# Squares of two score chunks moved from VectorE to ScalarE, and one VectorE pass for the heads' scales

## The chip, the core and the metric

The kernel runs on one core of one Trainium2 chip. The metric is the device time of one execution in microseconds (us). The core has four compute engines that run beside each other and meet at semaphores: TensorE (PE, with its weight loads as PEld), VectorE (DVE), ScalarE (ACT) and GpSimd (POOL); SyncE (SP) issues most of the DMA transfers. Each engine takes its instructions strictly in the order in which they are written, so an instruction that waits holds up all that stand behind it on its engine.

## The reference

The input is 4096 tokens of 128 features (16 sequences of 256). An attention layer with 16 heads of 8 features comes first, then a mixture of eight experts. The change touches only the attention's scores:

```
qn = q / |q| * s            kn = k / |k| * s            (per head, D = 8)
q_hyp, k_hyp = expmap0(qn), expmap0(kn)
inner = -q_hyp[0] * k_hyp[0] + sum(q_hyp[1:] * k_hyp[1:])
dist = arccosh(max(-inner, 1 + 1e-6))
scores_hyper = -(dist * dist) / curv_k                  (curv_k per head)
scores = (1 - alpha) * (q.k / sqrt(D)) + alpha * scores_hyper   (alpha per token and head)
attn = softmax(causal(scores)) * spike_mask ;  y = attn @ v
x = x + layernorm(y @ Wout + bout) ;  then layernorm, argmax routing, one expert of eight, layernorm
```

The kernel takes arccosh as ln(sqrt(z/2 + 1) + sqrt(z/2)) twice over, so each score needs two square roots, their sum, a logarithm, and the logarithm's square times a scale that belongs to the query's row and the head (`-4 * alpha / curv_k`, kept in `acb`).

## The kernel before

Queries lie on the 128 partitions. A batch is one sequence: two row tiles of 128 queries (tt = 0 and 1). Row tile 0 sees 128 keys, row tile 1 sees 256. The scores of one batch lie in six chunks of 128x1024 numbers in `za[:, par, c, :]` (`CHUNKS`, line 52). Chunks 0 and 1 belong to the first row tile: each has eight heads of 128 columns. Chunks 2 to 5 belong to the second: four heads of 256 columns each.

There are 16 batches. The attention runs as a software pipeline over steps s = 0 to 16 (`steps`, each engine's own `step`), written out by hand per engine. In step s the kernel builds the logarithms of batch s, finishes the scores of batch b = s - 1, and multiplies the probabilities of batches s - 1 and s - 2 with the values. Step 16 is the drain, in which the routing of the second layer also begins. The names used below, with the lines of the profile:

- `floor` (DVE, L1732): takes a chunk of the product out of PSUM into `zb`. ScalarE then takes two square roots (L1442 into `za`, L1445 in `zb`), VectorE (L1772) or, for chunks 0 and 1, GpSimd (L702) adds them, and ScalarE takes the logarithm (`log`, L1388).
- `square` (DVE, L1754): one instruction for each head of a chunk, v * scale * v. It waits for `l_ok` (the chunk's logarithm) and raises `x_ok`.
- `score_of` (DVE, L1765): adds the other product from PSUM and takes each row's maximum into `mxs`. GpSimd splits the maxima into three bf16 terms (`split_max`, L688 to L698).
- `turn_max` (PE, L992) transposes the terms, `evac_max` (ACT, L1402) takes them out into `mrow`, and `turn` (PE, L1007 and L1012) writes the transposed scores less their maxima into the two banks of `tra`. `exps` (ACT, L1395, two instructions) turns those into probabilities, and `attend` (PE, L1034) multiplies them with the values into `yps`.
- `feature_y` (ACT, L1408) takes `yps` of batch s - 2 out into `ysb`, and `untangle` (PE, L1047) transposes it.

What sets the order around the change is this. On ScalarE a step is: table load, six pairs of square roots, table load, `evac_max` 0, `exps` 5 of batch s - 2, `log` 0, `evac_max` 1, `exps` 0, `log` 1, `feature_y`, `evac_max` 2, `exps` 1, `log` 2, and so on to `evac_max` 5. On VectorE it is: floors 0 and 1, `square` 0, floors 2 and 3, `square` 1, floors 4 and 5, scores 0 and 1, and then `square`, the sum of the roots and the score for each of chunks 2 to 5, with `normalise` ahead of the last score. On TensorE it is: the products of floors 2 and 3, `turn` 5 and `attend` 2 of batch s - 2, the products of floors 4 and 5, `attend` 3, the products of scores 0 and 1, `attend` 4, the product of score 2, `turn_max` 0, the product of score 3, `turn` 0, `turn_max` 1, `attend` 5, the product of score 4, `turn` 1, `untangle`, `turn_max` 2, `attend` 0 and `turn` 2 of batch s - 1, the product of score 5, `turn_max` 3, `attend` 1, `turn` 3, the product of the next floor 0, `turn_max` 4, `turn` 4, the product of the next floor 1, `turn_max` 5. `turn` c waits in its first half for the probabilities of the half two places earlier (`exp_ok`), since they come out of the same PSUM bank.

GpSimd waits for `x_ok` of chunk 0 before it splits the next operands and for that of chunk 1 before it adds the roots of chunks 0 and 1.

Of the kernel before, what the change touches and what calls it, by code (L numbers as in the profile page):

```python
# [17 lines left out]
ALU = mybir.AluOpType  # L18
ACT = mybir.ActivationFunctionType
# [7 lines left out]
P = 128  # L27
# [7 lines left out]
def sandwich(nc, x, w_all, b_all, wout, bout, thr, log_k, qk_scale, wr, w1, b1, wo, bo, gamma, beta, out):  # L35
    N, C = x.shape
    H = log_k.shape[1]
# [14 lines left out]
    CHUNKS = [(0, (0, 1), (0, 1, 2, 3)), (0, (2, 3), (0, 1, 2, 3)), (1, (0, 1), (0, 1)),  # L52
              (1, (2, 3), (0, 1)), (1, (0, 1), (2, 3)), (1, (2, 3), (2, 3))]
    NC_ = len(CHUNKS)
    HALVES = 2 * NC_
    ZP = 2
    ZV = NC_ - ZP
    YW = H // 2 * (D + 1)

    def heads_of(c):  # L60

        tt, rows, quads = CHUNKS[c]
        width = P * (tt + 1)
        got = []
        for bank, r in enumerate(rows):
            for n, g in enumerate(quads):
                got.append((4 * g + r, bank * 512 + n * width, width))
        return got

    ctx = ExitStack()  # L70
    with ctx:
# [6 lines left out]
        def sem(name):  # L78
            return ctx.enter_context(nc.semaphore(name))
# [11 lines left out]
        za = sb("za", [P, 2, NC_, CH])  # L91
# [10 lines left out]

        vone = sb("vone", [P, 2, TB, H, YW])
        vflat = vone[:, :, :, :, :].rearrange("p u t h w -> p u t (h w)")
        ysb = sb("ysb", [YW, 2 * TB * P])
        acb = sb("acb", [P, 2, TB * H])
# [196 lines left out]
        z_ok = sem("z_ok")  # L303
        zp_ok = sem("zp_ok")
        l_ok = sem("l_ok")
        x_ok = sem("x_ok")
        e_ps = sem("e_ps")
        sc_ok = sem("sc_ok")
# [236 lines left out]
        def _(pool):  # L545
# [158 lines left out]
            def tables():  # L704

                pool.wait_ge(z_ok, NB * ZV)
                pool.wait_ge(tokh_ok, NB)
# [109 lines left out]
            def step(s, par, has_prev=True, has_two=True, work=True, build=True):  # L817
# [24 lines left out]
                if build:  # L842
                    pool.wait_ge(z_ok, s * ZV + 1)
                    lower(s + 1, HYP, 2, 4)
                split_max(b, bpar, 2)
                if build:
                    pool.wait_ge(z_ok, s * ZV + 2)
                    upper(s + 1, EUC)
                split_max(b, bpar, 3)
                if build:  # L850
                    pool.wait_ge(z_ok, s * ZV + 3)
                    lower(s + 1, EUC, 0, 2)
                split_max(b, bpar, 4)
                if build:
                    pool.wait_ge(z_ok, s * ZV + 4)
                    lower(s + 1, EUC, 2, 4)
# [59 lines left out]
        def _(pe):  # L916
# [100 lines left out]
            def attend(b, par, c):  # L1017
# [6 lines left out]
                for j in range(2):  # L1024
# [3 lines left out]
                    for g in quads:  # L1028
# [3 lines left out]
                        for t in range(tt + 1):  # L1032
                            first = h * YW - place * (D + 1)
                            last = nc.tensor.matmul(  # L1034
                                yps[0:YW, col:col + P], vflat[:, par, t, first:first + YW],
                                weights_of(b, k)[:, n, :], start=(k == 0 and n == 0),
# [252 lines left out]
        def _(act):  # L1289
# [93 lines left out]
            def log(s, par, c):  # L1383
                if c < ZP:
                    act.wait_ge(zp_ok, s * ZP + c + 1)
                else:
                    act.wait_ge(z_ok, s * ZV + c - ZP + 1)
                nc.scalar.activation(za[:, par, c, :], za[:, par, c, :], ACT.Ln).then_inc(l_ok, 1)  # L1388

            def exps(b, c):  # L1390
                for j in range(2):
# [169 lines left out]
            g = TG - 1  # L1561
# [7 lines left out]
        def _(dve):  # L1569
            V = nc.vector  # L1570
# [175 lines left out]

            def square(b, par, c):

                tt = CHUNKS[c][0]
                dve.wait_ge(l_ok, b * NC_ + c + 1)  # L1750
                dve.wait_ge(v_ok, 2 * b + 1)
                for h, col, width in heads_of(c):
                    v = za[:, par, c, col:col + width]
                    last = V.scalar_tensor_tensor(v, v, acb[:, par, tt * H + h:tt * H + h + 1], v, ALU.mult, ALU.mult)  # L1754
                last.then_inc(x_ok, 1)
# [352 lines left out]
            g = TG - 1  # L2108
# [52 lines left out]
```

## Time and profile before

| | us |
|---|---|
| median of three runs | 854.27 |
| lowest and highest | 852.03 and 858.81 |
| the profiled execution's own time | 856.73 |
| its span, first to last instruction | 854.9 |

| engine | busy us | share of the span | instructions |
|---|---|---|---|
| DVE | 739.0 | 86% | 2393 |
| PE | 619.7 | 72% | 5248 |
| ACT | 594.2 | 70% | 908 |
| POOL | 585.7 | 69% | 1102 |

The share of busy time is a mean over stages with different limits. Which engine is waited for in a stage is read from the stretches and the timelines of that stage. The attention's steps s = 2 to 14 lie between 139.64 and 594.86 us of the span, counted from one table load at the head of ScalarE's step to the next; the drain follows at about 608 us and the expert layer from about 738 us. PEclk is the TensorE clock that was granted: 1.00 is 2.4 GHz and 0.50 is 1.2 GHz.

### The profile page before, as it was taken

The numbers are of one execution on the slowest core, as the hardware profiler recorded it, in microseconds if no ns is written. First come the engines' busy times: TensorE is split into PE (matmuls) and PEld (weight loads), VectorE is DVE, ScalarE is ACT, GpSimd is POOL, SyncE is SP. The second block draws the span as 40 slices with busy tenths as digits, with TensorE's granted clock in tenths as the row PEclk, the third lists the DMA queues.
The fourth block names the chain that finished last, engine by engine and source line by source line (L and its number), as shares of the span: only waits on it lengthen the run. The fifth ranks groups of instructions, "written<-read, shape, count | busy, mean of one in ns | idle before, by whom it ended". The sixth has DMA issues, their size and how long they took to land. (4 is left out here: it accounts for less than half of the span.)

```text
span 854.9 us, 17068 instructions
## 1 busy us (share of the span) xinstructions
PE 619.7 (72%) x5248; PEld 497.5 (58%) x5248; DVE 739.0 (86%) x2393; ACT 594.2 (70%) x908; POOL 585.7 (69%) x1102
## 2 busy tenths in 40 slices
PE   2761247878778789788798888879799852399960
PEld 1430035757566567676675666657678742399960
DVE  5769999988999999999999999899988875068882
ACT  3769738797887978978879788697755530167752
POOL 5597347867778778788787887865663577117775
PEclk9985559899999999999999999899899865599985
DMA  4022012112111121121121211204200024765610
GB/s 118 1 50 49 0 25 26 26 26 51 26 26 26 26 51 26 26 50 19 33 26 27 50 26 26 48 3 97 82 9 1 1 76 152 225 205 176 203 49 17
DMA packets 87272, 46.62 MB, mean 55 GB/s; under 512 B 70011, under 2 KB 78718, under 8 KB 87184
## 3 DMA queue, kind: packets, MB, share of 16 engines
q1 hardware_dynamic: 84368, 39.12, 20.1%
q0 software_dynamic: 2816, 6.43, 2.1%
q8 instruction: 42, 0.69, 0.3%
q14 instruction: 46, 0.38, 0.1%
HBM read 21.12 MB, written 8.16 MB: 34 GB/s over the span
## 5 line engine op out<-in xcount | busy, mean ns | idle before, releaser
L1754 DVE SCALAR_TENSOR_TENSOR za<-za,acb 128x256 f32<-128x256 f32 (+1 forms) x512 | 200.0, 454 | 1.9 <-POOL acb L661 1.9
L1765 DVE CUSTOM_DVE_ANT_0 za<-score,za 128x256 f32<-128x256 f32 (+1 forms) x512 | 148.0, 351 | 1.5 <-PE score L961 0.5
L953 PE MATMUL score<-opd 32*128 32x256 f16 (+1 forms) x1024 | 79.2, 253 | 87.0 <-DVE zb L1732 76.2
L1034 PE MATMUL yps<-pt,vone 128*72 128x128 f32 x1024 | 132.9, 286 | 0.0
L1732 DVE TENSOR_SCALAR zb<-score 128x1024 f32<-128x1024 f32 x96 | 113.5, 1214 | 17.4 <-PE score L953 17.2
L1034 PEld LDWEIGHTS yps<-pt,vone 128*72 128x72 f32 x1024 | 120.5, 151 | 8.5 <-issue 4.2
L1012 PE MATMUL tra<-ident,za 128*128 128x128 f32 x768 | 122.4, 284 | 0.0
L953 PEld LDWEIGHTS score<-opd 32*128 32x128 f16 x1024 | 30.2, 94 | 129.9 <-DVE zb L1732 101.8
L1007 PE MATMUL tra<-mrow,pick 128*128 128x256 bf16 (+1 forms) x512 | 77.0, 256 | 39.5 <-ACT pt L1395 15.0
L1442 ACT ACTIVATE za<-zb 128x1024 f32<-128x1024 f32 x96 | 100.2, 1044 | 6.5 <-DVE zb L1732 6.4
L1445 ACT ACTIVATE zb<-zb 128x1024 f32<-128x1024 f32 x96 | 101.5, 1057 | 3.0
L1388 ACT ACTIVATE za<-za 128x1024 f32<-128x1024 f32 x96 | 101.5, 1062 | 0.0
L702 POOL TENSOR_TENSOR za<-za,zb 128x1024 f32<-128x1024 f32 x32 | 75.2, 2371 | 35.1 <-DVE za L1754 33.9
L1402 ACT ACTIVATE mrow<-yps 12x128 bf16<-12x128 bf16 (+1 forms) x96 | 25.9, 270 | 100.0 <-PE yps L992 99.3
L1012 PEld LDWEIGHTS tra<-ident,za 128*128 128x128 f32 x768 | 92.0, 147 | 1.6
L652 POOL TENSOR_TENSOR stk<-vec,stk 128x256 f16<-128x256 f32 x128 | 86.3, 696 | 1.8
L1772 DVE TENSOR_TENSOR za<-za,zb 128x1024 f32<-128x1024 f32 x64 | 78.5, 1231 | 0.0
L1007 PEld LDWEIGHTS tra<-mrow,pick 128*128 128x128 bf16 x512 | 44.0, 102 | 51.0 <-issue 40.9
L1395 ACT ACTIVATE pt<-tra 128x512 f32<-128x512 f32 x128 | 69.8, 597 | 4.3 <-PE tra L1012 2.9
L645 POOL TENSOR_SCALAR stk<-vec 128x256 f16<-128x256 f32 x128 | 50.8, 424 | 27.2 <-DVE za L1754 26.6
L695 POOL TENSOR_TENSOR mrest<-mrest,mterm 128x4 f32<-128x4 f32 (+1 forms) x96 | 55.0, 573 | 7.7
L885 POOL DMA_INDIRECT out_x<-zb,za x40 | 42.5, 1063 | 13.7 <-issue 11.2
(267 smaller groups left out, 1334.9 us busy)
## 6 DMA issues: line engine op xcount, KB each, us to landing
za<-in_w SPq DMA_DIRECT2D x40, 256.0 KB, 3.1
za<-rows_d SPq DMA_DIRECT2D x40, 132.0 KB, 2.4
rows_d<-vec SPq DMA_DIRECT2D x9, 132.0 KB
out_x<-zb,za POOLq DMA_INDIRECT x40, 2.5
xin<-in_x SPq DMA_DIRECT2D x1, 512.0 KB, 5.2
opd<-stk SPq DMA_TRANSPOSE x32, 4.2
rows_d<-big,zb POOLq DMA_INDIRECT x32, 2.4
big<-in_wo SPq DMA_DIRECT2D x1, 256.0 KB
```

The lines of the kernel that those rows point to most:

```text
L652: last = nc.gpsimd.tensor_tensor(low, given, high, ALU.subtract)
L953: last = nc.tensor.matmul(bank2[:, col:col + width], opd[32 * r:32 * r + 32, par, kind, 0, tt, g, :], opd[32 * r:32 * r + 32, par, kind, 1 ...
L1007: nc.tensor.matmul(tra[j][:, n * width:(n + 1) * width].rearrange("p (t q) -> p t q", q=P), pick[nh][:, head:head + 1].broadcast_to([P, P] ...
L1012: last = nc.tensor.matmul(tra[j][:, n * P:(n + 1) * P], za[:, par, c, j * 512 + n * P:j * 512 + (n + 1) * P], ident[:, :], start=False, st ...
L1034: last = nc.tensor.matmul(yps[0:YW, col:col + P], vflat[:, par, t, first:first + YW], weights_of(b, k)[:, n, :], start=(k == 0 and n == 0) ...
L1388: nc.scalar.activation(za[:, par, c, :], za[:, par, c, :], ACT.Ln).then_inc(l_ok, 1)
L1442: nc.scalar.activation(za[:, par, c, :], zb[:, c, :], ACT.Sqrt, scale=0.5 / (HS * HS)).then_inc(s1_ok, 1)
L1445: nc.scalar.activation(zb[:, c, :], zb[:, c, :], ACT.Sqrt, bias=1.0, scale=0.5 / (HS * HS)).then_inc(s_ok, 1)
L1732: V.tensor_scalar(zb[:, c, :], bank2[:, :], M_MIN * HS * HS, -HS * HS, ALU.max, ALU.add).then_inc(w_ok, 1)
L1754: last = V.scalar_tensor_tensor(v, v, acb[:, par, tt * H + h:tt * H + h + 1], v, ALU.mult, ALU.mult)
L1765: last = V.tensor_tensor_reduce(out=v, in0=bank2[:, col:col + width], in1=v, scale=1.0, scalar=-3.0e38, op0=ALU.add, op1=ALU.max, accum_ou ...
L1772: V.tensor_tensor(za[:, par, c, :], za[:, par, c, :], zb[:, c, :], ALU.add).then_inc(z_ok, 1)
```

## The change

ScalarE takes, behind the logarithm of chunk 0 and of chunk 1, one `Square` of the chunk in place. It waits for its own logarithm by a new semaphore (`ln_ok`), and `l_ok` is now raised by the `Square`. VectorE's `square` of these two chunks becomes one multiplication of the whole chunk, 128x1024, by the scales, which are read with a step of zero over the 128 columns of a head. Chunks 2 to 5 are as before.

```diff
+    SQ = 2
...
+        ln_ok = sem("ln_ok")
...
-                nc.scalar.activation(za[:, par, c, :], za[:, par, c, :], ACT.Ln).then_inc(l_ok, 1)
+                v = za[:, par, c, :]
+                if c >= SQ:
+                    nc.scalar.activation(v, v, ACT.Ln).then_inc(l_ok, 1)
+                    return
+                nc.scalar.activation(v, v, ACT.Ln).then_inc(ln_ok, 1)
+                act.wait_ge(ln_ok, s * SQ + c + 1)
+                nc.scalar.activation(v, v, ACT.Square).then_inc(l_ok, 1)
...
-                tt = CHUNKS[c][0]
+                tt, rows, quads = CHUNKS[c]
                 dve.wait_ge(l_ok, b * NC_ + c + 1)
                 dve.wait_ge(v_ok, 2 * b + 1)
+                if c < SQ:
+                    n, width = len(quads), P * (tt + 1)
+                    v = za[:, par, c, :].rearrange("p (r g w) -> p r g w", r=2, w=width)
+                    a = acb[:, par, tt * H:(tt + 1) * H].rearrange("p (g r) -> p r g", r=4)
+                    a = a[:, rows[0]:rows[0] + 2, quads[0]:quads[0] + n]
+                    V.tensor_tensor(v, v, a.unsqueeze(3).broadcast_to([P, 2, n, width]), ALU.mult).then_inc(x_ok, 1)
+                    return
                 for h, col, width in heads_of(c):
```

How ScalarE's instructions stand in the middle of a step, from the table load behind the square roots to `evac_max` 2. `mrow` is written by `evac_max`, `za` by `log`, `ysb` by `feature_y`, and `pt` or `xin` hold the probabilities. Before:

```order
L1447 ACT_TABLE_LOAD
L1402 ACTIVATE mrow<-yps 24x128
L1395 ACTIVATE xin<-tra 128x512 x2
L1388 ACTIVATE za<-za 128x1024
L1402 ACTIVATE mrow<-yps 24x128
L1395 ACTIVATE pt<-tra 128x512 x2
L1388 ACTIVATE za<-za 128x1024
L1408 ACTIVATE ysb<-yps 72x512
L1402 ACTIVATE mrow<-yps 12x128
```

The same place with the change (L1394 is the logarithm, L1396 the square):

```order
L1455 ACT_TABLE_LOAD
L1410 ACTIVATE mrow<-yps 24x128
L1403 ACTIVATE xin<-tra 128x512 x2
L1394 ACTIVATE za<-za 128x1024
L1396 ACTIVATE za<-za 128x1024
L1410 ACTIVATE mrow<-yps 24x128
L1403 ACTIVATE pt<-tra 128x512 x2
L1394 ACTIVATE za<-za 128x1024
L1396 ACTIVATE za<-za 128x1024
L1416 ACTIVATE ysb<-yps 72x512
L1410 ACTIVATE mrow<-yps 12x128
```

One square now stands ahead of the second `mrow`, and the second one ahead of `ysb`; no table load has come in. VectorE's part of a step from floors 0 and 1 to floors 4 and 5, before:

```order
L1732 TENSOR_SCALAR zb<-score 128x1024 x2
L1754 SCALAR_TENSOR_TENSOR za<-za,acb 128x128 x8
L1732 TENSOR_SCALAR zb<-score 128x1024 x2
L1754 SCALAR_TENSOR_TENSOR za<-za,acb 128x128 x8
L1732 TENSOR_SCALAR zb<-score 128x1024 x2
```

And with the change:

```order
L1740 TENSOR_SCALAR zb<-score 128x1024 x2
L1765 TENSOR_TENSOR za<-za,acb 128x1024
L1740 TENSOR_SCALAR zb<-score 128x1024 x2
L1765 TENSOR_TENSOR za<-za,acb 128x1024
L1740 TENSOR_SCALAR zb<-score 128x1024 x2
```

Nothing changed its place among the others here: eight instructions became one, twice. The order on TensorE, GpSimd and SyncE is the same as before.

## Rows read from the trace of the kernel before

**Rows 1.** Stretches, one for each step of ScalarE, in the columns named:
```profile
core 0: us, PE busy (x) PEld busy (x) DVE busy (x) ACT busy (x) POOL busy (x), PEclk, DMA share, GB/s
212.65:246.85 34.20, 27.32 (x264) 21.49 (x262) 33.02 (x109) 28.88 (x39) 26.32 (x53) 1.00 0.17 32
315.26:349.46 34.20, 28.96 (x264) 23.02 (x262) 34.09 (x110) 28.88 (x39) 27.15 (x58) 0.95 0.16 31
486.58:522.34 35.76, 28.98 (x264) 22.82 (x262) 34.08 (x110) 29.00 (x39) 29.29 (x62) 0.95 0.17 32
522.34:559.29 36.95, 30.06 (x264) 23.97 (x262) 32.93 (x110) 29.00 (x39) 27.52 (x60) 0.91 0.16 29
559.29:594.86 35.57, 28.69 (x264) 22.59 (x262) 33.50 (x110) 28.88 (x39) 24.88 (x51) 0.95 0.18 34
```

**Rows 2.** Timeline of VectorE, the second floor of step 5:
```profile
245.20 1.23 DVE L1732 TENSOR_SCALAR zb<-score 128x1024 f32<-128x1024 f32 x1 [1.06 <-PE score L953]
```

**Rows 3.** Timeline of ScalarE, one step (start, us, what, [idle before]):
```profile
330.48 1.09 ACT L1395 ACTIVATE xin<-tra 128x512 f32<-128x512 f32 x2
332.91 0.27 ACT L1402 ACTIVATE mrow<-yps 24x128 bf16<-24x128 bf16 x1 [0.40 <-PE yps L992]
334.18 1.06 ACT L1388 ACTIVATE za<-za 128x1024 f32<-128x1024 f32 x1
335.12 0.59 ACT L1408 ACTIVATE ysb<-yps 72x512 f32<-72x512 f32 x1
344.90 0.27 ACT L1402 ACTIVATE mrow<-yps 12x128 bf16<-12x128 bf16 x1 [1.37 <-PE yps L992]
364.51 0.27 ACT L1402 ACTIVATE mrow<-yps 24x128 bf16<-24x128 bf16 x1
```

**Rows 4.** Timeline of TensorE in the same step:
```profile
331.23 0.38 PE L1007 MATMUL tra<-mrow,pick 128*128 128x128 bf16 x4 [0.44 <-ACT xin L1395]
336.59 0.42 PE L1047 MATMUL bld<-ident,ysb 72*128 72x72 f32 x4
344.65 0.22 PE L992 MATMUL yps<-identb,mterm 128*12 128x128 bf16 x1
```

**Rows 5.** Timeline of ScalarE, two square roots, the second behind the first:
```profile
316.55 1.06 ACT L1442 ACTIVATE za<-zb 128x1024 f32<-128x1024 f32 x1
317.64 1.06 ACT L1445 ACTIVATE zb<-zb 128x1024 f32<-128x1024 f32 x1
```

**Rows 6.** Groups of instructions with their shapes (busy us, mean ns):
```profile
L1321 ACT ACTIVATE za<-big 128x1024 f32<-128x1024 f32 x8 | 8.5, 1059 | 0.2
```

**Rows 7.** Timeline of VectorE, from `square` 0 to the next score:
```profile
314.74 3.13 DVE L1754 SCALAR_TENSOR_TENSOR za<-za,acb 128x128 f32<-128x128 f32 x8
317.80 2.34 DVE L1732 TENSOR_SCALAR zb<-score 128x1024 f32<-128x1024 f32 x2
320.06 2.59 DVE L1754 SCALAR_TENSOR_TENSOR za<-za,acb 128x128 f32<-128x128 f32 x8
322.57 2.35 DVE L1732 TENSOR_SCALAR zb<-score 128x1024 f32<-128x1024 f32 x2
329.93 1.22 DVE L1772 TENSOR_TENSOR za<-za,zb 128x1024 f32<-128x1024 f32 x1
331.06 0.42 DVE L1765 CUSTOM_DVE_ANT_0 za<-score,za 128x256 f32<-128x256 f32 x1
```

**Rows 8.** Timeline of GpSimd, one conversion beside VectorE's sum of 329.93:
```profile
329.85 1.35 POOL L693 CAST mterm<-mrest 128x8 bf16<-128x8 f32 x1 [0.17 <-POOL mrest L690]
```

**Rows 9.** Timeline of TensorE, `turn` 0 in step 14; and ScalarE's `ysb` in step 13:
```profile
575.26 0.58 PE L1007 MATMUL tra<-mrow,pick 128*128 128x128 bf16 x4 [2.37 <-ACT big L1395]
544.64 0.60 ACT L1408 ACTIVATE ysb<-yps 72x512 f32<-72x512 f32 x1 [1.03 <-PE yps L1034]
```

**Rows 10.** Stretches at `attend` 4 of step 7 and from `turn` 0 of step 14:
```profile
325.70:329.30 3.60, 3.60 (x20) 3.27 (x19) 3.60 (x29) 3.52 (x5) 3.08 (x7) 0.53 0.01 2
574.90:578.30 3.40, 3.04 (x18) 2.56 (x19) 3.40 (x11) 1.72 (x4) 2.92 (x7) 0.50 0.17 34
```

## The prediction

> **What bounds the kernel now.** I read four views. The table of engines says that VectorE is busiest, 86% of the span. The stretches, cut at ScalarE's table load at the head of each step, say whether that is the limit: the reader should compare the lengths with VectorE's busy time. Eight of the thirteen steps s = 2 to 14 last 34.20 to 34.38 us (two of them stand there), 273.9 us together or 34.24 in the mean; the other five last 35.50 to 37.51. VectorE is busy 33.02 us in the first row and 34.09 in the second, and both last 34.20 [rows 1]. A length that stays while VectorE's work moves by a microsecond is not set by VectorE. Its own timeline shows the wait: 1.06 us ahead of the second floor, for a product of TensorE [rows 2].
>
> The timelines of ScalarE and TensorE show what does set it, a ring through both. `exps` 5 starts at 330.48, and TensorE begins `turn` 0 at 331.23, some 0.15 us behind its first half [rows 3, 4]. From there to `turn_max` 4 at 344.65 TensorE works without a gap: `turn` 0, `turn_max` 1, `attend` 5, a product, `turn` 1, `untangle` at 336.59, `turn_max` 2 and so on [rows 4]. ScalarE takes that up at 344.90 and then has no gap through `exps` 3 and 4, two logarithms, the table load, twelve square roots and the table load, until the next step's first `mrow` at 364.51 [rows 3]. That is 34.2 us once round. Inside it ScalarE's middle part is slack: it waits 0.40 us ahead of the second `mrow`, its `ysb` ends at 335.71, and `untangle`, which needs it, comes only at 336.59 behind `turn` 1, so 0.73 us are left there beyond the 0.15 of the hand-over [rows 3, 4].
>
> **VectorE's side.** `square` 0 takes 3.06 us from its start to the next floor's, `square` 1 takes 2.51 [rows 7]. The new pass isn't in this trace. Its nearest row is the sum of two 128x1024 chunks in SBUF, 1.22 us long and 1.13 from its start to the next one's [rows 7]; the scales are read with a step of zero, which might make it slower, and were it as slow as the eight it replaces, nothing would be saved, so the price lies between 1.13 and 3.06 and I take 1.13, as size and operands are the same. That saves 1.93 and 1.38, together 3.31 us a step. All of it falls in front of waits: VectorE's floor for the next step waits for a product that the ring times. So I cost it at nothing in steps 2 to 15. What covers it is the ring; what is late next is VectorE's own wait of rows 2, which grows to about 4 us. In step 1, where no batch s - 2 is there and the ring is open, VectorE's saving can come out: between 0 and 3.3 us, I take 2. In the drain TensorE works through a list of its own, and I take 0 of at most 3.3.
>
> **GpSimd.** It sees `x_ok` sooner, which helps. But a sum of two SBUF chunks on VectorE stretches a small conversion beside it to 1.35 us [rows 8]. By this a new pass can hold GpSimd up by at most its 1.2 us. It starts the operands and the roots' sums up to 3.3 us sooner, so I cost this at nothing. The Trainium skill has the same as a rule ("SBUF — State Buffer", section "SBUF: two separate sides"): a VectorE instruction with two SBUF inputs and a GpSimd instruction lock each other out for their whole length. The trace agrees, by that row.
>
> **ScalarE's side.** A `Square` of 128x1024 already runs at the start of the kernel, 1059 ns each [rows 6]. One that must wait for the instruction ahead starts 1.09 us behind its start [rows 5]; what follows a logarithm without waiting starts 0.94 behind it (334.18 to 335.12) [rows 3]. So each square pushes what is behind it by 1.09. The first one stands ahead of the second `mrow`, which could have started at 332.40; it now starts at 333.49, 0.58 late. The second stands ahead of `ysb`: 335.12 + 0.58 + 1.09 = 336.79. It ends at 337.38, and `untangle` follows at 337.53 instead of 336.59. Everything on TensorE is in order behind it, so the ring is 0.94 us longer: 35.18 us with the clock as it is in these eight steps. No table load is added, as the order shows.
>
> **TensorE's clock.** That is not all, since TensorE now finishes its part ahead of `turn` 0 sooner, while `turn` 0 itself waits for ScalarE's fixed row of table loads and roots. Today it idles 0.44 us there in an ordinary step and 2.37 in step 14 [rows 4, 9]. From 574.90 on, with that gap just behind it, the granted clock is 0.50 (1.2 GHz) [rows 10], and this step takes 35.57 us, others of the kind 35.50 and 35.76, and 36.95 where it stays low for longer and even `ysb` waits 1.03 us for `attend` 5 [rows 1, 9]. The same drop at `attend` 4 [rows 10] costs an ordinary step nothing. With floors up to 3.3 us sooner I expect 3.5 to 4.5 us of idle time ahead of `turn` 0 in every step, and the low clock behind it in seven of eight. Such a step: `turn` 0 at half clock makes the second `mrow` 1.33 late (35.57 - 34.24), which hides the first square; the second still counts, so `ysb` starts at 332.91 + 1.33 + 2.21 + 1.09 = 337.54, and `untangle` at 338.28, 1.69 late: 35.93 us. In the long kind TensorE is 2.7 late and hides both squares: 36.95. Three short ones to one long, as today, give 36.2.
>
> **The sum.** Eight steps: seven at 36.2 and one at 35.18 is 288.6, less 273.9, makes +14.7. The five steps that are long already and step 15: short ones gain about 0.3 each, +1.2 in all. Step 1: -2. Together +13.9. The profiled execution took 856.73, 2.5 above the median of 854.27, so the forecast is 870.6 for one like it and 868 for the median.
>
> **Rivals.**
> *The ring grows but the clock holds* (0.15): 8 x 0.94 + 1.2 - 2 = +6.7, 861 us; with step 1 at -3.3 it is 859.6. For it: four steps in this trace (from 212.65) run at 1.00 throughout. Against it: the gap of 2.37 us is followed by the low clock.
> *The clock even recovers* (0.10): the long steps become 35.18 too. They are five, 181.3 us now, 175.9 then, so -5.4 - 1.2 against the former: about 854, no change.
> *VectorE was the limit after all* (0.08): this is faster. Place: floors to `square` 1 in each step; price 3.31 us; fourteen steps give -46 us, but ScalarE's 28.88 busy us and two squares leave no step below 31.1, so -42 us, 812. It decides if the gap of rows 2 is made up by VectorE's own lateness. For it: VectorE's 86%, and a step in which only 0.1 us of it is free [rows 1]. Against it: 1.06 us of waiting at an unchanged 34.20. A small part, 10 to 20 us, is likelier than all. The Trainium skill ("Perfetto Trace Analysis", section "Optimizing Scalar/DVE Operations") says that where VectorE is saturated, handing work to ScalarE may make sense, and that grouping into larger operations helps. By that rule this rival would be the forecast.
> *Worse than forecast* (0.12): the clock stays low up to `untangle` in every step, as in the step of 36.95. 8 x 2.71, 3 x 1.3 for the short ones of today, + 1.2 - 2 = +25, 879. Against it: one step in four of those with the gap does so now.
> The forecast itself has 0.55.
>
> **Range and chances.** The forecast's own range is 862 to 874 (the mix of short and long steps, step 1 between 0 and -3.3). For 8 in 10 I take 854 to 878: it holds the first rival and most of the second, and leaves out the third and the end of the last. A change of 1% (8.5 us) is about what can be told from none. Faster by more than that: 0.08. Within it, 845.7 to 862.8: the first two rivals and the low edge of the forecast, 0.27. Slower: 0.65.
>
> **What would show it.** In the changed profile: ScalarE's steps of 35.2 to 37 us, none of 34.2. VectorE's wait for TensorE ahead of the floors grown to some 4 us a step, and its busy time down by 45 to 50. `untangle` right behind `ysb`, with a wait on ScalarE. 3.5 us or more idle ahead of `turn` 0, and a granted clock near 0.50 behind it. Two ScalarE instructions of 1.06 us in a row at the two places, with no table load. The forecast is wrong if the steps are below 34.2 (then VectorE was the limit), if `untangle` starts no later behind `exps` 5 than 6.1 us (then the squares were hidden), or if the clock stays at 1.00 through `turn` 0.

## The result, and the profile after

The changed kernel takes 873.1 us (median of four runs, 872.61 to 875.52), where the kernel before, run beside it on the same chip, takes 853.15. The ratio is 1.0235, with a 95% interval of 1.0197 to 1.0273: slower by 20 us. Its profiled execution took 872.81 us, 2.2 more than the 870.6 forecast for one like that of before.

The page's span and its busy times:

```profile
span 871.1 us, 16876 instructions
PE 627.4 (72%) x5248; PEld 507.2 (58%) x5248; DVE 698.7 (80%) x2169; ACT 627.5 (72%) x940; POOL 592.4 (68%) x1102
```

VectorE does 40.3 us less work than the 739.0 of before, ScalarE 33.3 more than its 594.2, and the span has grown by 16.2 (from 854.9). The stretches, cut as in [rows 1] at the table load at the head of ScalarE's step (time, PE, PEld, DVE, ACT, POOL busy, PEclk, DMA share, GB/s). Three in a row, and a cut-out of the first that covers `turn` 0:

```profile
321.22:357.03 35.81, 28.45 (x264) 22.45 (x262) 31.07 (x96) 30.99 (x41) 27.70 (x57) 0.90 0.16 30
357.03:393.43 36.40, 29.07 (x264) 23.32 (x262) 30.96 (x96) 30.98 (x41) 27.85 (x57) 0.91 0.16 30
393.43:430.40 36.97, 29.64 (x264) 23.87 (x262) 30.97 (x96) 31.07 (x42) 27.80 (x57) 0.91 0.16 30
334.00:341.00 7.00, 3.80 (x25) 3.32 (x26) 7.00 (x24) 6.30 (x10) 5.74 (x16) 0.55 0.40 75
```

No step of 34.2 us is left. From the third of the thirteen on the lengths go round in threes (35.8, 36.4, 37.0); they are 36.38 in the mean over all thirteen (473.0 us together), where they were 35.02 (455.2). That is +17.8; what lies ahead of the first of these heads is 0.8 shorter (138.85 against 139.64), and what lies behind the last one 0.8 (259.25 against 260.04), and the three make the span's +16.2. Of VectorE's 33 to 34 us a step some 31 are left, so it is further from being the bound than before. The last row shows the low clock: 0.55 over 7 us, from well ahead of `turn` 0 (337.20) to the start of `attend` 5 behind it.

ScalarE's timeline from `exps` 5 to `ysb`, the answer to [rows 3] (start, us, what, [idle before]):

```profile
336.46 1.08 ACT L1403 ACTIVATE xin<-tra 128x512 f32<-128x512 f32 x2
337.43 1.06 ACT L1394 ACTIVATE za<-za 128x1024 f32<-128x1024 f32 x1
338.52 1.06 ACT L1396 ACTIVATE za<-za 128x1024 f32<-128x1024 f32 x1
340.17 0.27 ACT L1410 ACTIVATE mrow<-yps 24x128 bf16<-24x128 bf16 x1 [0.59 <-PE yps L994]
...
341.43 1.06 ACT L1394 ACTIVATE za<-za 128x1024 f32<-128x1024 f32 x1
342.52 1.06 ACT L1396 ACTIVATE za<-za 128x1024 f32<-128x1024 f32 x1
343.48 0.58 ACT L1416 ACTIVATE ysb<-yps 72x512 f32<-72x512 f32 x1
```

And TensorE's, the answer to [rows 4]:

```profile
332.17 0.23 PE L994 MATMUL yps<-identb,mterm 128*24 128x128 bf16 x1 [1.13 <-POOL mterm L700]
337.20 0.58 PE L1009 MATMUL tra<-mrow,pick 128*128 128x128 bf16 x4 [4.15 <-ACT xin L1403]
344.11 0.47 PE L1049 MATMUL bld<-ident,ysb 72*128 72x72 f32 x4
```

Each square starts 1.09 us behind its logarithm. The first one costs nothing in this step: the second `mrow` still waits 0.59 us for TensorE. The second one stands in front of `ysb`, which ends at 344.06, and `untangle` follows at 344.11: 7.65 us behind `exps` 5 where it was 6.11. Ahead of `turn` 0 TensorE is idle for 4.15 us, and `turn` 0 itself runs at half speed, 0.58 us for what took 0.38.

### The profile page after: what moved, and what is told of

Read it like the earlier page. It is cut to its first block, busy times and chain, and to the rows that moved or that the text cites. A ratio compares the mean times of both kernels' runs of the same rounds, so it can differ in the third digit from the quotient of the medians.

```text
span 871.1 us, 16876 instructions
## 1 busy us (share of the span) xinstructions
PE 627.4 (72%) x5248; PEld 507.2 (58%) x5248; DVE 698.7 (80%) x2169; ACT 627.5 (72%) x940; POOL 592.4 (68%) x1102
## 4 chain that ended last, share of the span: by engine, by line
PE 32%; ACT 23%; issue 17%; DVE 11%; POOL 10%; DMA 1%; POOLq 0%; SPq 0%; ACTq 0%; DVEq 0%
PE yps L1036 11%; ACT za L1450 10%; PE tra L1014 7%; PE tra L1009 4%; POOL rows_d L769 3%; POOL out_x L887 3%; ACT pt L1403 3%; ACT za L1392 2%; ACT L1455 2%; ACT L1450 2%; POOL zb L775 2%; PE score L955 2%; DVE zb L1740 1%; PE score L1262 1%; PE score L963 1%
## 5 line engine op out<-in xcount | busy, mean ns | idle before, releaser
L1009 PE MATMUL tra<-mrow,pick 128*128 128x256 bf16 (+1 forms) x512 | 81.4, 269 | 75.8 <-ACT xin L1403 45.3
L1014 PE MATMUL tra<-ident,za 128*128 128x128 f32 x768 | 131.5, 299 | 0.0
L1036 PE MATMUL yps<-pt,vone 128*72 128x128 f32 x1024 | 126.2, 277 | 0.0
L1036 PEld LDWEIGHTS yps<-pt,vone 128*72 128x72 f32 x1024 | 113.6, 144 | 7.8 <-issue 3.0
L1769 DVE SCALAR_TENSOR_TENSOR za<-za,acb 128x256 f32<-128x256 f32 x256 | 117.1, 517 | 0.0
L955 PE MATMUL score<-opd 32*128 32x256 f16 (+1 forms) x1024 | 74.3, 254 | 56.4 <-DVE zb L1740 44.7
L654 POOL TENSOR_TENSOR stk<-vec,stk 128x256 f16<-128x256 f32 x128 | 101.2, 813 | 1.6
L1014 PEld LDWEIGHTS tra<-ident,za 128*128 128x128 f32 x768 | 98.9, 156 | 1.7
L704 POOL TENSOR_TENSOR za<-za,zb 128x1024 f32<-128x1024 f32 x32 | 75.3, 2373 | 10.5 <-DVE za L1765 8.7
L1392 ACT ACTIVATE za<-za 128x1024 f32<-128x1024 f32 x64 | 67.8, 1063 | 0.0
L690 POOL CAST mterm<-mxs 128x4 bf16<-128x4 f32 (+1 forms) x96 | 22.9, 238 | 57.7 <-DVE mxs L1780 32.8
```

The costliest lines, as they stand in the source:

```text
L654: last = nc.gpsimd.tensor_tensor(low, given, high, ALU.subtract)
L955: last = nc.tensor.matmul(bank2[:, col:col + width], opd[32 * r:32 * r + 32, par, kind, 0, tt, g, :], opd[32 * r:32 * r + 32, par, kind, 1 ...
L1009: nc.tensor.matmul(tra[j][:, n * width:(n + 1) * width].rearrange("p (t q) -> p t q", q=P), pick[nh][:, head:head + 1].broadcast_to([P, P] ...
L1014: last = nc.tensor.matmul(tra[j][:, n * P:(n + 1) * P], za[:, par, c, j * 512 + n * P:j * 512 + (n + 1) * P], ident[:, :], start=False, st ...
L1036: last = nc.tensor.matmul(yps[0:YW, col:col + P], vflat[:, par, t, first:first + YW], weights_of(b, k)[:, n, :], start=(k == 0 and n == 0) ...
L1392: nc.scalar.activation(v, v, ACT.Ln).then_inc(l_ok, 1)
```

## The experiments

Eleven more kernels, each timed beside the kernel before on its chip. They ran in three groups on three chips (the first four, the next four, the last three), so between groups the ratios are the safer comparison. The steps and the clock are those of the one profiled execution of each. "Low clock" is where in the step the granted clock was 0.50, counted from the head. `turn` 0 starts 16.0 us behind the head at the earliest (16.7 in the first of the thirteen steps); `attend` 4 starts 9.5 to 10.5 us behind it where VectorE works head by head, and 7.3 in the changed kernel.

| kernel | median us | ratio to before (95%) | steps 2 to 14 | low clock |
|---|---|---|---|---|
| changed kernel | 873.1 | 1.0235 (1.0197 to 1.0273) | 35.8, 36.4, 37.0 | in all, from 12 to 15 on, 6.8 us |
| squares only | 870.2 | 1.0193 (1.0146 to 1.0240) | 35.8; once 35.24 | in all, mostly from 15 or 17 on, 3.4 us |
| pass only | 872.2 | 1.0222 (1.0184 to 1.0259) | 35.4 to 37.0 | in all |
| late squares | 872.6 | 1.0226 (1.0185 to 1.0267) | 35.4 to 37.0 | in all |
| changed, filler | 859.4 | 1.0044 (1.0012 to 1.0076) | 35.25, the first 35.98 | none but the first 6 us of the first |
| late squares, filler | 844.7 | 0.9877 (0.9821 to 0.9934) | 34.20, the first 35.66 | in the first alone |
| one square | 852.3 | 0.9987 (0.9945 to 1.0029) | 34.2, the first two 37.5 and 35.5 | at `attend` 4 in eight, from 15.5 on in the first two |
| before, filler | 849.1 | 0.9942 (0.9913 to 0.9972) | 34.2 | none |
| ring cut | 836.8 | 0.9775 (0.9716 to 0.9834) | 33.26, two of 36.7 and 36.8, three of 34.0 to 34.4 | in those two, the last, and the head of the first |
| before, log 4 early, filler | 846.9 | 0.9943 (0.9913 to 0.9973) | 33.5 to 35.2 | in two (35.19 and 34.76) |
| ring cut, more filler | 835.5 | 0.9779 (0.9690 to 0.9868) | 33.26, three of 35.5 to 36.1 | in those three and the head of the first |
| second square later, filler | 842.9 | 0.9873 (0.9790 to 0.9955) | 34.20, the first two 35.4 and 35.6 | at the head of the first, and in the second |

**Squares on ScalarE only.** The other half of the change is undone: VectorE again takes a head at a time, with the scale and a `min` in place of the second factor, so that it works as long as before.

```diff
-                    last = V.scalar_tensor_tensor(v, v, acb[:, par, tt * H + h:tt * H + h + 1], v, ALU.mult, ALU.mult)
+                    last = V.scalar_tensor_tensor(v, v, acb[:, par, tt * H + h:tt * H + h + 1], v,
+                                                  ALU.mult, ALU.min if c < SQ else ALU.mult)
```

> ScalarE squares the logarithms of chunks 0 and 1 as in the change, and VectorE keeps one instruction per head for them (sixteen of 128x128, scale times square and a minimum that changes nothing), so VectorE's time is that of the kernel before. My theory (the ring through ScalarE and TensorE, plus a clock that drops in the gap that a quicker VectorE opens): the ring is 0.94 us longer and no new gap opens, so most steps of 34.2 us become 35.2, and the ratio to the kernel before is 1.006 to 1.012 (858 to 863 us). Rival A (every microsecond on ScalarE counts, clock or not): 2.2 us a step, about 885 us. Rival B (the slowdown comes from VectorE's long pass and its lock on GpSimd): no change, 853.

Measured: 870.2. My expectation missed. A stretch, and a cut-out of it around `turn` 0:

```profile
212.51:248.28 35.77, 28.89 (x264) 22.85 (x262) 32.89 (x110) 30.99 (x41) 26.78 (x57) 0.95 0.16 31
228.40:231.90 3.50, 3.43 (x25) 3.00 (x26) 3.50 (x9) 3.42 (x6) 2.85 (x7) 0.68 0.32 43
```

The one step in which the clock falls at `attend` 4 lasts 35.24 us, which is the longer ring alone; in ten others it falls just ahead of `turn` 0 or behind it and they last 0.55 more, and two last 36.73 and 37.41. So the low clock comes although VectorE does all of its old work. TensorE waits 2.36 us ahead of `turn` 0 in most steps (its row stands under "one square"), as in the long steps of the kernel before, where I had written that no new gap opens. A ring and a clock that I had priced apart are not independent; what moves the low clock from `attend` 4 to `turn` 0 stays open.

**The pass only.** ScalarE takes no square, so the squares of these two chunks are left out; VectorE keeps the single pass.

```diff
-                if c >= SQ:
-                    nc.scalar.activation(v, v, ACT.Ln).then_inc(l_ok, 1)
-                    return
-                nc.scalar.activation(v, v, ACT.Ln).then_inc(ln_ok, 1)
-                act.wait_ge(ln_ok, s * SQ + c + 1)
-                nc.scalar.activation(v, v, ACT.Square).then_inc(l_ok, 1)
+                nc.scalar.activation(v, v, ACT.Ln).then_inc(l_ok, 1)
```

> VectorE multiplies chunks 0 and 1 by the scales in one pass, and ScalarE does not square: the squares of these two chunks are left out, so their scores are not the reference's. My theory: ScalarE's part of the ring is that of the kernel before, but TensorE gets a gap of over 3 us ahead of turn 0 and the clock drops behind it, so steps last 35.5 to 37 us, some 36.1 in the mean, and the ratio is 1.010 to 1.018 (862 to 868 us), though VectorE does 3.3 us less in each step. Rival A (only ScalarE's added work costs): no change or up to 1 percent faster. Rival C (VectorE was a limit too): clearly faster, 830 or less.

Measured: 872.2, steps of 36.22 in the mean. A stretch, a cut-out of the step ahead of it, and that step's `turn` 0:

```profile
246.20:282.67 36.47, 29.12 (x264) 23.37 (x262) 30.99 (x96) 29.01 (x39) 27.87 (x57) 0.91 0.16 30
224.50:231.30 6.80, 4.61 (x33) 4.11 (x33) 6.80 (x22) 5.06 (x9) 5.70 (x15) 0.63 0.67 81
```
```profile
226.69 0.58 PE L1009 MATMUL tra<-mrow,pick 128*128 128x128 bf16 x4 [4.14 <-ACT xin L1398]
```

ScalarE's work is what it was (29.0 us), VectorE's is 2 to 3 us less, and the kernel is 2.2% slower. A saving on an engine with slack costs 19 us by itself: TensorE is early, waits 4.14 us ahead of `turn` 0, and the clock is low in and behind that wait. I had expected 862 to 868: right in kind, too small.

**Both squares late.** All of the change, but the squares stand behind logarithms 2 and 3, where the ring has slack, with a semaphore of their own for VectorE.

```diff
+            def square_late(s, par, c):
+                v = za[:, par, c, :]
                 act.wait_ge(ln_ok, s * SQ + c + 1)
-                nc.scalar.activation(v, v, ACT.Square).then_inc(l_ok, 1)
+                nc.scalar.activation(v, v, ACT.Square).then_inc(sq_ok, 1)
...
+                    if c in (2, 3):
+                        square_late(s, par, c - 2)
```

> The change in full, but the two squares stand behind the logarithms of chunks 2 and 3 on ScalarE, where it waits 1.4 to 1.7 us for TensorE, with a semaphore of their own. My theory: the squares are hidden there and the gap ahead of turn 0 and the low clock stay, so it comes out as the pass alone does, 862 to 869 us, 4 to 10 us under the change. Rival A (ScalarE's added work costs wherever it stands): 873 as the change.

Measured: 872.6, steps of 36.23 in the mean: no gain over 873.1. As long as the clock falls, the place of the squares is hidden.

**The change with a filler.** Ahead of `turn` 0 TensorE gets 14 matmuls whose output nobody reads, in its idle gap. Nothing else differs from the changed kernel.

```diff
+                    if has_two:
+                        reuse(pe, y_ok, a)
+                        for _ in range(14):
+                            nc.tensor.matmul(bldf, identb[:, :], maskb[:, :].unsqueeze(1).broadcast_to([P, 4, P]),
+                                             start=True, stop=True)
```

> The change in full, and 14 matmuls of 128x512 in bf16 into the idle bank bld on TensorE between the product of score 3 and turn 0, which nobody reads. They need about 3.1 us at 2.4 GHz of the gap of 4.15 us. My theory: the clock stays up, the ring is 35.2 us in every step instead of 36.4 in the mean, and the time is 856 to 860 us, 13 to 17 under the change. Rival (the ring grew for another reason than the clock): 873 or more.

Measured: 859.4, 13.7 us under the changed kernel. A stretch, and TensorE's timeline around `turn` 0:

```profile
211.56:246.81 35.25, 30.10 (x278) 22.73 (x276) 31.08 (x96) 31.00 (x41) 28.03 (x57) 1.00 0.16 31
```
```profile
223.23 3.19 PE L1138 MATMUL bld<-maskb,identb 128*128 128x512 bf16 x14
227.53 0.38 PE L1009 MATMUL tra<-mrow,pick 128*128 128x128 bf16 x4 [1.11 <-ACT xin L1408]
...
233.89 0.47 PE L1049 MATMUL bld<-ident,ysb 72*128 72x72 f32 x4 [0.83 <-ACT ysb L1421]
```

TensorE does more work and the kernel is faster: the filler takes 3.19 us of the gap, and twelve of the thirteen steps run at 1.00 throughout and last 35.24 to 35.26. The first lasts 35.98; its first 6 us are still at 0.50. What is left is the longer ring, now in plain sight: `untangle` waits 0.83 us for `ysb`.

**Late squares with the filler.** The two edits before this one together.

> The two squares behind the logarithms of chunks 2 and 3, and the 14 unread matmuls ahead of turn 0. My theory: neither the ring nor the clock is touched then, every step lasts 34.2 to 34.3 us, thirteen of them 445 where the kernel before takes 455, and the time is 841 to 846 us. Rival (the squares cost wherever they stand): steps of 35.2 us and 859 as with the squares in their first places.

Measured: 844.7, and the first kernel that beats the one before (by 1.2%). Twelve of the thirteen steps last 34.19 to 34.21; the first, with the low clock in it, lasts 35.66. One of the twelve:

```profile
206.41:240.61 34.20, 29.89 (x278) 22.75 (x276) 30.96 (x96) 30.75 (x42) 28.00 (x57) 1.00 0.17 32
```

This closes a table of two by two. Squares early or late, without the filler: 873.1 and 872.6. With it: 859.4 and 844.7. The place of the squares is worth nothing at the low clock and 14.7 us at the full one; the clock is worth 13.7 us with the squares early and 27.9 with them late (by the ratios 1.7% for the place, and 1.9% and 3.5% for the clock). Counted from the best of the four, the longer ring alone costs 14.7 us, the low clock alone 27.9, and both together only 28.4: the low clock hides the ring, and it takes both cures to get rid of the loss.

**One square.** Only chunk 0 is squared on ScalarE (SQ = 1), and VectorE keeps its sixteen instructions.

> Only chunk 0 is squared on ScalarE, in the place that the change gives it, and VectorE keeps its sixteen instructions. By the ring's own working the one square makes ysb 0.58 us late, less than the 0.73 us that untangle leaves it, so the ring stays at 34.2 and the time at that of the kernel before, 851 to 859 us. Rival (a square costs its 1.09 us, and any lengthening opens the gap for the low clock): steps of 35.3 to 35.8, 865 to 870 us.

Measured: 852.3, no change; ratio 0.9987. Ten steps last 34.19 to 34.22 (the others 37.51, 35.51 and 34.73, the first two as in the kernel before). So the first square is free, and of what ScalarE's part costs all hangs on the second. Its stretch at full clock:

```profile
212.37:246.56 34.19, 27.31 (x264) 21.48 (x262) 32.77 (x110) 29.92 (x41) 25.99 (x54) 1.00 0.22 31
```

It also has something that I can't explain. `turn` 0 of this step and of the first step shown of "squares only" stand 15.96 us behind their heads, with the same gap in front, and so does that of the kernel before in its step from 212.65:

```profile
228.33 0.38 PE L1009 MATMUL tra<-mrow,pick 128*128 128x128 bf16 x4 [2.36 <-ACT xin L1403]
```
```profile
228.47 0.38 PE L1009 MATMUL tra<-mrow,pick 128*128 128x128 bf16 x4 [2.36 <-ACT xin L1403]
```
```profile
228.62 0.38 PE L1007 MATMUL tra<-mrow,pick 128*128 128x128 bf16 x4 [2.37 <-ACT xin L1395]
```

The first is this kernel, where the clock stays at 1.00; the second is "squares only", where it falls a little over 1 us later, at about 229.6; the third is the kernel before, where it stays at 1.00 again [rows 1]. The gap ahead of `turn` 0 therefore does not tell by itself whether the clock falls.

**The kernel before with a filler** of 8 such matmuls.

> The kernel before with 8 unread matmuls (1.8 us at 2.4 GHz) ahead of turn 0, where its long steps idle 2.37 us. If its five long steps come from the clock alone, all steps last 34.2 to 34.4 us and the time is 841 to 846 us, so the same as the late squares with their filler: VectorE's saving is then worth nothing by itself. Rival (VectorE's saving counts once the clock is held): this stays at 850 or more, since the filler also fills the 0.44 us gap of an ordinary step and delays turn 0.

Measured: 849.1, ratio 0.9942. The clock stays at 1.00, and the long steps are gone (34.19 to 34.28, the first 34.92). The step shown is as long as the ordinary ones of the kernel before, with or without their low clock at `attend` 4, so only the long ones had something to give. The steps came out as expected, the time did not, and neither did the rival's 850. The thirteen steps take 445.6 us, in the late squares with the filler 446.1, so inside them VectorE's saving is indeed worth nothing; yet the medians lie 4.4 us apart (0.9942 against 0.9877). In the two profiles (spans of 846.3 and 839.1) the whole difference stands outside the steps: 4.9 us ahead of them (141.42 against 136.55), of which 3.8 come before the first square root and so before anything that differs, and 2.8 behind them (259.32 against 256.48). The step:

```profile
210.54:244.74 34.20, 29.11 (x272) 22.27 (x270) 33.29 (x111) 28.87 (x40) 26.73 (x58) 1.00 0.17 32
```

**The ring cut.** With both causes gone VectorE has room, so the ring itself can be shortened: logarithm 4 goes ahead of `mrow` 4 and `exps` 4 behind logarithm 5, the squares stand behind `ysb` and behind logarithm 2, and 10 filler matmuls ahead of `turn` 0.

```diff
-                    log(s, par, c)
+                    if c != 4:
+                        log(s, par, c)
+                    if c == 3:
+                        log(s, par, 4)
...
+                    if c in (1, 2):
+                        square_late(s, par, c - 1)
...
-                    if has_prev and c < 5:
+                    if has_prev and c < 4:
                         exps(s - 1, c)
                 if has_prev:
+                    exps(s - 1, 4)
                     evac_max(s - 1, 5)
```

> VectorE's passes kept; on ScalarE the squares stand behind ysb and behind logarithm 2, and logarithm 4 goes behind logarithm 3, ahead of the wait for evac_max 4, which takes one logarithm (0.95 us) out of the ring; 10 unread matmuls ahead of turn 0. My theory: the ring is 33.25 us and VectorE, at 31 us of work, lets it be, so thirteen steps take 432 to 436 us and the time is 828 to 835 us. Rival A (another engine or VectorE bounds at 34.2): 841 to 846. Rival B (more waits of ScalarE are used up than there are): 846 or more.

Measured: 836.8, 2.2% under the kernel before. Two stretches, and TensorE's timeline in the second:

```profile
204.87:238.14 33.27, 28.98 (x272) 22.34 (x272) 31.49 (x96) 30.79 (x41) 28.25 (x59) 1.00 0.17 33
238.14:274.86 36.72, 31.65 (x272) 23.33 (x272) 31.27 (x96) 30.77 (x41) 30.36 (x62) 0.91 0.16 30
```
```profile
251.85 0.28 PE L995 MATMUL yps<-identb,mterm 128*24 128x128 bf16 x1 [3.01 <-POOL mterm L701]
...
253.01 4.47 PE L1139 MATMUL bld<-maskb,identb 128*128 128x512 bf16 x10
257.28 0.63 PE L1010 MATMUL tra<-mrow,pick 128*128 128x128 bf16 x4
```

The ring is 0.94 us shorter, as worked out, but two steps cost 3.5 us more each and three others 0.7 to 1.1, 442.0 in thirteen; this is why it lies above my 828 to 835. In the step shown TensorE waits 3.01 us for GpSimd ahead of `turn_max` 0, the clock is low from then on, and the ten filler matmuls take 4.47 us for the 2.32 of a step at full clock. They stand ahead of `turn` 0, which starts 19.1 us behind the head in place of 16.0. So at the low clock most of the loss is the filler's own. In the step from 341.38 TensorE waits 3.01 us at the same place, the clock stays at 1.00, and the step lasts 33.96.

**The kernel before, with logarithm 4 early and the filler.** The same cut without VectorE's saving.

> The kernel before (squares on VectorE, one instruction per head) with the same cut of the ring as the ring-cut kernel, logarithm 4 behind logarithm 3, and 8 unread matmuls ahead of turn 0. VectorE's work of 33.0 to 34.1 us a step is untouched. My theory: the ring could turn in 33.25 us, but VectorE now sets the pace, so steps last 33.6 to 34.2 us, 843 to 848 us in all: VectorE's relief is worth the rest down to the ring-cut kernel. Rival (VectorE never bounds): 33.3 us a step and 830 to 837.

Measured: 846.9. The ratio is 0.9943, and without the cut it was 0.9942 (849.1 on another chip), so by itself the cut gives nothing. The steps last 33.48 to 35.19. One of them, and TensorE's timeline in it:

```profile
207.13:241.38 34.25, 28.97 (x270) 22.31 (x270) 33.65 (x110) 28.90 (x40) 27.05 (x58) 1.00 0.19 37
221.64 0.23 PE L992 MATMUL yps<-identb,mterm 128*24 128x128 bf16 x1 [0.62 <-POOL mterm L698]
...
224.08 0.39 PE L1007 MATMUL tra<-mrow,pick 128*128 128x128 bf16 x4
```

Two things hold such a step up. VectorE is busy for 33.65 us of it, more than the 33.26 that the cut ring takes elsewhere; 0.49 of the 0.60 us left is its wait for a floor's product. And `turn_max` 0 starts 14.5 us behind the head, where it was 12.6 in the first stretch of the ring cut; with the eight filler matmuls behind it, `turn` 0 starts 16.95 us behind the head without any idle time in front, 1.0 us late, which is as much as the step is longer than 33.26. So VectorE is near its limit here, but not the only thing that binds: no kernel with fewer filler matmuls was run. What stands is that the same cut is worth 1.7% more in a kernel that has VectorE's saving (836.8, 0.9775), together with the squares on ScalarE and two more filler matmuls.

**The ring cut with more filler**, 6 matmuls ahead of `turn_max` 0, where TensorE idles too. I thought that the idle time there brought the two long steps.

> The ring-cut kernel with 6 more unread matmuls ahead of turn_max 0, in the 1.9 us that TensorE waits there for GpSimd. Two of its thirteen steps still lasted 36.7 and 36.8 us with a granted clock of 0.50 from turn 0 on. My theory: these two go, all steps last 33.3 to 33.5 us, and the time falls by 6 to 8 us to 828 to 832. Rival (the two come from something else than the gap): 835 to 838 as before.

Measured: 835.5 in the median, the profiled execution 839.17, and three steps of 35.5 to 36.1 in place of two. That theory fell. A step at full clock, the one behind it, and rows of GpSimd and TensorE in the latter:

```profile
272.82:306.08 33.26, 30.34 (x278) 22.94 (x278) 32.16 (x96) 30.76 (x42) 27.96 (x56) 1.00 0.22 33
306.08:342.15 36.07, 31.86 (x278) 23.44 (x278) 32.40 (x96) 30.76 (x42) 30.45 (x64) 0.95 0.21 31
```
```profile
319.40 0.96 POOL L701 CAST mterm<-mrest 128x8 bf16<-128x8 f32 x1 [0.17 <-POOL mrest L698]
```
```profile
320.42 0.23 PE L995 MATMUL yps<-identb,mterm 128*24 128x128 bf16 x1 [2.06 <-POOL mterm L701]
...
321.13 4.01 PE L1144 MATMUL bld<-maskb,identb 128*128 128x512 bf16 x10
```

Here GpSimd is late: `turn_max` 0 starts 14.2 us behind the head (12.6 in the step before), TensorE idles 2.06 us ahead of it in spite of the filler there, and behind that the clock is low. The ten matmuls then take 4.01 us for 2.32, and `turn` 0 starts 2.8 us late, which is the step's whole excess. GpSimd's own lateness has two parts: its sums of the roots start at 313.01, 6.8 us behind the head, where it was 6.0, and the conversion at 319.40 takes 0.96 us for 0.22. From the first operand instruction to the sums it needs the same time in both steps (7.82 and 7.87 us), so VectorE's passes beside it don't explain the first part; what does stays open.

**The second square behind `ysb`**, all else as in the change with the filler.

```diff
+                if c == 0:
+                    squared(s, par, c)
...
+                    if c == 1:
+                        squared(s, par, 1)
```

> The change with the 14 unread matmuls, and the second square moved behind ysb; the first one stays where the change has it. By the working of the ring the first square makes ysb 0.58 us late, which untangle's 0.73 us hide, so the steps fall from 35.25 back to 34.2 to 34.35 us and the time from 859 to 845 to 848. Rival (each square costs half of the 0.94): steps of 34.7 and 852.

Measured: 842.9, ratio 0.9873. The first two steps last 35.37 and 35.57, the other eleven 34.20 or 34.21. Against 859.4 (1.0044) only one instruction has changed places with its neighbour:

```profile
210.41:244.62 34.21, 29.89 (x278) 22.75 (x276) 31.27 (x96) 30.88 (x41) 27.67 (x57) 1.00 0.17 32
```

So the longer ring is wholly the second square ahead of `ysb`.

## Why the prediction came out as it did

**The bound** was read rightly, with one reservation: the kernel before waits ahead of a floor in most steps, but not in those from 281.05, 315.26 and 452.38, where VectorE hardly idles at all. VectorE lost 40.3 us, where 45 to 50 were announced, and in the steps nothing came back. (The forecast's 3.31 us a step came from one step of 3.13 and 2.59 us [rows 7]; over all sixteen batches the same instructions take 82.9 us, 5.2 each, and the passes in their place 39.4.) VectorE's wait ahead of the floors grew from 17.2 to 54.0 us, and the two in one step below make the 4 us a step that were announced, where one of 1.06 stood [rows 2]. The rows of the instructions replaced and of the waits, before:

```profile
L1754 DVE SCALAR_TENSOR_TENSOR za<-za,acb 128x128 f32<-128x128 f32 x256 | 82.9, 392 | 1.9 <-POOL acb L661 1.9
DVE zb L1732 <- PE score L953: 17.2, 14, 2.1
```

And the waits with the change, in all and in one step:

```profile
DVE zb L1740 <- PE score L955: 54.0, 28, 2.1
```
```profile
352.35 1.22 DVE L1740 TENSOR_SCALAR zb<-score 128x1024 f32<-128x1024 f32 x1 [2.11 <-PE score L955]
...
355.38 1.22 DVE L1740 TENSOR_SCALAR zb<-score 128x1024 f32<-128x1024 f32 x1 [1.81 <-PE score L955]
```

The rule of the Trainium skill that would have made the rival of 812 us the forecast ("Perfetto Trace Analysis", section "Optimizing Scalar/DVE Operations": work can be handed to ScalarE where VectorE is saturated) speaks of a saturated engine. A busy share of 86% with a wait for TensorE in most steps was not that: with the saving alone the kernel took 872.2 us. In the cut ring, where VectorE was near its limit, the saving did pay (846.9 against 836.8).

**The pass** takes 1235 ns in the mean of 32, as the nearest row said (1.22 for the sum, [rows 7]), and reading the scales with a step of zero costs nothing:

```profile
L1765 DVE TENSOR_TENSOR za<-za,acb 128x1024 f32<-128x1024 f32 x32 | 39.4, 1235 | 1.9 <-POOL acb L663 1.9
```

**GpSimd** is held up beside it, as [rows 8] let expect. The second pass runs from 324.11 to 325.38, and this entry of GpSimd takes 2.29 us, where the same two instructions took 1.30 with no pass beside them (in a step of the ring cut with more filler):

```profile
323.62 2.29 POOL L654 TENSOR_TENSOR stk<-vec,stk 128x256 f16<-128x256 f32 x2
```

The steps show no cost of that at the full clock, as forecast: with the passes and the squares late they last 34.20, as without the passes. Whether it costs something in the cut ring is not shown.

**The ring's term** was forecast as 0.94 us a step. With the clock at 1.00 the steps last 35.25, 1.05 more than 34.20: the same mechanism and place, a tenth more. The first square is free (one square: 34.2) and the second is all of it (second square later: 34.2).

**The clock's term** is the step that was mis-sized. I had the low clock in seven steps of eight, a mix of three short ones to one long, and one ordinary step at 35.18. It fell in all thirteen: four of 35.8 us, four of 36.3 to 36.4, three of 36.9 to 37.0, and the first two of 36.6 and 36.7. The eight steps that had been ordinary take 290.4 us in place of 273.9, +16.5 against the forecast of +14.7: seven at 36.2 and one at 35.18 are 36.07 in the mean, measured are 36.30. I had also put its start behind `turn` 0, as in [rows 10]; it begins 12 to 15 us behind the head, ahead of `turn` 0, and lasts 6.8 us where it mostly was 3.4 in the kernel before. And the gap was read too simply. The forecast set 0.44 us in an ordinary step against 2.37 in step 14, and took the gap for what brings the low clock. But 0.44 is the gap of a step in which `attend` 4 ran at the low clock (3.58 us for the 1.91 of the step from 212.65) and used the idle time up; the three ordinary steps at full clock have 2.37 (the row of 228.62 above), 1.88 and 1.85. So the low clock behind every gap of 4 us was expected on thinner ground than the text says, and the hit is there in part luck.

**How the sum splits.** Steps of 34.20 would make 444.6 in thirteen; before took 455.2, so 10.6 are the clock's there. Steps of 35.25 would make 458.3; the changed kernel took 473.0, so 14.7 are the clock's. The difference of 17.8 is +13.7 by the ring and +4.1 by the clock. But this split holds only in this order. The kernels that leave the ring alone (pass only, late squares) lose nearly as much, by the clock: 13 steps of 36.22 are 470.9, 26.3 above 444.6. The prediction let a short step of low clock hide the first square and a long one hide both; the runs show more than that, 36.38 with both squares ahead of `ysb` and 36.22 with none, so that nearly all of ScalarE's added work is hidden at the low clock.

**Step 1 and what lies behind the steps**: -0.8 where I took -2, -0.8 where I took +0.3 for step 15. The five steps that were long already take 182.6 in place of 181.3, +1.3 where I had +0.9. So the whole is +16.5 + 1.3 - 0.8 - 0.8 = +16.2, against +14.7 + 1.2 - 2 = +13.9. The -0.8 ahead of the thirteen steps hides a hit. The first square root of step 1, before and after:

```profile
94.92 1.06 ACT L1442 ACTIVATE za<-zb 128x1024 f32<-128x1024 f32 x1 [5.19 <-DVE zb L1732]
```
```profile
95.75 1.06 ACT L1450 ACTIVATE za<-zb 128x1024 f32<-128x1024 f32 x1 [3.04 <-DVE zb L1740]
```

It comes 0.8 us later with the change, and so does already the first root of step 0 (69.81 against 69.01), ahead of which nothing differs. From the root shown to the head of step 2 it takes 43.1 us in place of 44.7, so 1.6 us of VectorE's saving do come out, near the 2 that were taken.

**The rivals.** That the ring grows and the clock holds (861) needed the filler: 859.4. Its grounds did not carry, and they were misread: only three steps from 212.65 on run at 1.00 throughout, and the fourth is the second row of [rows 1], with 0.95. VectorE as the limit (812) was refuted by the waits; that the clock recovers (854) did not come, nor did every step reach the 36.95 of the longest one (879): three of thirteen did.

## What to carry to other kernels

An engine that is 86% busy is a reason to look for its waits, not to unload it: here 2 to 3 us a step taken from VectorE bought nothing and cost 19 us, since TensorE then stood idle at the wrong moment. Look in each candidate for the instruction that the other engine waits for next (here `ysb`) and put the new work behind it, not in front; one swap was worth some 15 us (1.7%). Where a stretch of low clock stands in the trace beside a wait of TensorE, try a few matmuls without a reader in the wait before anything is concluded about another edit, because the low clock hides what the edit is worth. Give them less time than the wait has: where TensorE came late or the clock fell all the same, they stood in the way of `turn` 0 and cost 1 to 3 us a step.

## What the runs showed of the hardware

- The same work of TensorE can be hit or spared by the low clock with the same 2.36 us of idle time ahead of `turn` 0 (one square and squares only), and with the same 3.01 us ahead of `turn_max` 0 (two steps of the ring cut). In the kernel before, the low clock lies at `attend` 4 in five ordinary steps, where it costs at most 0.2 us, and at `turn` 0 in the long ones. What places it stays open; that enough matmuls in the gap keep it away is shown in the kernels with a filler, for nearly all steps at 34.20 and 35.25; of those at 33.26 some still fell into it.
- A filler matmul of 128x512 took 228 ns at the full clock (3.19 us for 14) and 447 ns in a stretch that was wholly at the low clock (4.47 for 10).
- A `Square` behind a logarithm needs no table load: 33.9 us for 32, 1058 ns each, 1.09 us from start to start with the wait between them.
